# Routing stage: the bias behind both deviations on GpSimd, and the choice of experts one pair of groups later on VectorE

### What does this kernel compute?

```python
out = _layernorm(x1 + ff, g2, beta2)
...
x = x + _L0_attn_ref(_layernorm(x, axis=-1), ...)
x = x + _L0_ffn_ref(_layernorm(x, axis=-1), ...)
...
gates = jnp.einsum('bsd,ed->bse', x, gate_w)
scores = jax.nn.sigmoid(gates.astype(jnp.float32))
sel_scores = scores + expert_bias
_, inds = jax.lax.top_k(sel_scores, K)          # K = 8 of E = 16
selected = jnp.take_along_axis(scores, inds, axis=-1)
selected = selected / selected.sum(axis=-1, keepdims=True)
selected = selected * ROUTE_SCALE
onehot = jax.nn.one_hot(inds, E, dtype=selected.dtype)
combine = jnp.einsum('bske,bsk->bse', onehot, selected)
```

### Which lines change?

In the routing stage GpSimd's round is reordered: the bias of pair i - 2 is added last, behind both deviations and behind the multiplication of kept scores, which now belongs to pair i - 3. VectorE runs `choose` and `combine` for pair i - 3 where it ran them for pair i - 2; the residual part `low` stays with pair i - 2. The loops get one more round.

```diff
-        LAST = 2
+        LAST = 3
...
                 for i in range(N2 + LAST):
-                    if in_range(i - 2):
-                        selection(i - 2)
                     if in_range(i):
                         deviation1(i)
                     if in_range(i - 1):
                         deviation2(i - 1)
+                    if in_range(i - 3):
+                        keep(i - 3)
                     if in_range(i - 2):
-                        keep(i - 2)
+                        selection(i - 2)
...
                     if in_range(i - 1):
                         outer_statistics(i - 1)
-                    if in_range(i - 2):
-                        choose(i - 2)
+                    if in_range(i - 3):
+                        choose(i - 3)
                     if in_range(i):
                         centre(i)
...
                     if in_range(i - 2):
                         low(i - 2)
-                        combine(i - 2)
+                    if in_range(i - 3):
+                        combine(i - 3)
```

### Where does the old version spend its time?

The page is one execution under the profiler, slowest core; times in us unless marked ns, Lnnn a source line. Parts: engine busy times, 40 slices in busy tenths (PEclk is TensorE's granted clock), DMA queues, the critical chain, the costliest instruction groups (busy, mean ns, idle before and its releaser), DMA issues.

```text
span 2130.5 us, 40727 instructions
## 1 busy us (share of the span) xinstructions
PE 1961.6 (92%) x15662; PEld 1503.8 (71%) x15712; DVE 1287.7 (60%) x3127; ACT 785.7 (37%) x1382; POOL 333.6 (16%) x617
## 2 busy tenths in 40 slices
PE   5899988889999986668999999999999999999998
PEld 3444444366666664447888888888888888888887
DVE  4777777726767675774555555555555555555554
ACT  2666666625554542332222222222222222222222
POOL 4555555211212111330000000000000000000000
PEclk9999999979999995558999999999999999999999
DMA  5455455110101001100000000000000000000002
GB/s 168 146 151 155 139 158 149 27 39 22 32 22 32 22 12 55 35 20 16 16 16 16 16 1 16 16 16 16 1 16 16 16 1 16 16 16 1 1 11 70
DMA packets 67951, 90.74 MB, mean 43 GB/s; under 512 B 10288, under 2 KB 44208, under 8 KB 67504
## 3 DMA queue, kind: packets, MB, share of 16 engines
q1 hardware_dynamic: 46256, 50.25, 8.1%
q10 hardware_dynamic: 21504, 37.88, 5.5%
HBM read 73.00 MB, written 14.73 MB: 41 GB/s over the span
## 4 chain that ended last, share of the span: by engine, by line
PE 54%; issue 0%; DVE 0%; DVEq 0%
PE y_ps L1633 18%; PE gate_ps L1618 18%; PE up_ps L1618 18%; DVE q_all L1700 0%; DVEq L1591 0%
## 5 line engine op out<-in xcount | busy, mean ns | idle before, releaser
L1658 ACT ACTIVATE silu<-gate_ps 128x512 f32<-128x512 f32 x272 | 162.7, 598 | 844.0 <-PE gate_ps L1618 844.0
L1684 DVE TENSOR_TENSOR h<-up_ps,silu 128x512 f32<-128x512 f32 x272 | 188.1, 692 | 452.7 <-PE up_ps L1618 452.7
L1633 PE MATMUL y_ps<-w_hi,h_hi 128*128 128x256 f32 x1088 | 307.6, 283 | 1.6 <-issue 1.6
L1633 PE MATMUL y_ps<-w_lo,h_hi 128*128 128x256 f32 x1088 | 307.4, 283 | 0.0
L1633 PE MATMUL y_ps<-w_hi,h_lo 128*128 128x256 f32 x1088 | 307.4, 282 | 0.0
L1700 DVE SCALAR_TENSOR_TENSOR q_all<-y_ps,comb_all,q_all 128x256 f32<-128x256 f32 x544 | 237.8, 479 | 73.0 <-PE y_ps L1633 72.2
L490 DVE TENSOR_REDUCE top<-s_ps 128x1 f32<-128x257 f32 x512 | 196.8, 415 | 85.9 <-PE s_ps L240 85.3
L1633 PEld LDWEIGHTS y_ps<-w_hi,h_hi 128*128 128x128 f32 x1088 | 207.7, 191 | 7.7 <-issue 1.8
L1633 PEld LDWEIGHTS y_ps<-w_lo,h_hi 128*128 128x128 f32 x1088 | 207.4, 191 | 6.7
L1633 PEld LDWEIGHTS y_ps<-w_hi,h_lo 128*128 128x128 f32 x1088 | 208.1, 191 | 0.0
L359 ACT ACTIVATE probs<-t_ps 128x512 f32<-128x512 f32 x256 | 153.3, 603 | 91.9 <-PE t_ps L249 56.5
(11 more groups left out here) (216 smaller groups left out, 3090.5 us busy)
## 6 DMA issues: line engine op xcount, KB each, us to landing
ctx_sb<-in_ctx_t ACTq DMA_DIRECT2D x32, 1028.0 KB, 6.6
raw<-in_experts SPq DMA_DIRECT2D x17, 768.0 KB, 4.2
parts_scratch<-kv_parts SPq DMA_DIRECT2D x96, 64.5 KB
k_stack<-parts_scratch SPq DMA_DIRECT2D x64, 96.8 KB
x_sb<-in_x ACTq DMA_DIRECT2D x32, 128.0 KB, 3.0
x_c<-in_x SPq DMA_DIRECT2D x16, 256.0 KB, 2.8
x_scratch<-x_b SPq DMA_DIRECT2D x16, 256.0 KB, 2.2
x_f<-x_scratch SPq DMA_DIRECT2D x16, 256.0 KB, 2.7
```

Source lines behind the costliest of these rows:

```text
L1633: mm = nc.tensor.matmul(y_ps[j % 2][:, c, :], hp[:, 2 * (j % 2) + half, P * c:P * (c + 1)], wp[:, e % 2, 2, half, :], start=(i == 0), stop ...
L1658: nc.scalar.activation(silu[:, u % 2], gate_ps[u % 2][:], ACT.Silu).then_inc(s["silu_out"], 1)
L1684: nc.vector.tensor_tensor(h[:, u % 2], up_ps[u % 2][:], silu[:, u % 2], ALU.mult).then_inc(s["h_out"], 1)
```

### How fast was the old version?

| what | value |
|---|---|
| median of 3 runs | 2127.76 us (2125.51 to 2131.55) |
| the profiled execution's own time | 2132.29 us |
| span of the profiled execution | 2130.5 us |
| TensorE busy | 1961.6 us, 92% |
| VectorE busy | 1287.7 us, 60% |
| ScalarE busy | 785.7 us, 37% |
| GpSimd busy | 333.6 us, 16% |
| mean granted TensorE clock | 0.943 |

### What was expected?

The prediction took GpSimd's wait for the score to bound the routing stage at 8.10 us per pair, then TensorE at 6.6 to 6.7 us. 14.5 x 1.47 = 21.3 us; 2127.8 - 21.8 = 2106 us, range 2099 to 2113.

### Did it help?

New time over old: 0.9872, so faster.

| kernel | median | lowest to highest |
|---|---|---|
| before | 2126.67 us (4 runs) | 2125.51 to 2131.55 |
| after | 2101.27 us (4 runs) | 2095.33 to 2103.85 |

The ratio of after to before is 0.9872, with a 95% interval from 0.9845 to 0.9899: faster by 1.3%. The page of the profile after answers to the table of before; its profiled execution took 2103.85 us.

A forecast was written before the change was run, and what follows sets the result against it.

The forecast's parts named there:

- The ring through GpSimd's bias: Routing stage: GpSimd stands at the bias for the previous pair's score, about 5.0 us each, setting 8.10 us per pair.
- the ring is spread over two rounds: Routing stage: with the bias behind the deviations, the wait for the score about halves, to some 4 us per pair.
- TensorE's order binds next: Routing stage after the change: TensorE's round, first transpose to end of next feed matmuls, takes 6.63 us.
- VectorE is close behind: Routing stage after the change: VectorE's 8.10 us round less its waits of 1.34 and 0.61 us leaves 6.15 us.
- 14 to 15 steady rounds: Routing stage: some 14 to 15 rounds in steady state, counted as 14.5 x 1.47 = 21.3 us gained.
- the ends: Ends of the routing stage: expected to add or take a microsecond or so.
- It would end slower: GpSimd's small operations stretch, or it stands for VectorE's choice: shift 0.5 us later per round, 7 us, 2135 us; chance 0.02.

### Why was the prediction nearly right?

The main cause of the gain: GpSimd works its list in order, and with the bias of one pair's scores ahead of the next pairs' deviations it stood about 5.0 us per round for the score, in the last 1.8 us of which statistics that it could have used lay ready. Normalisation, gates and the next score hung on those deviations, so that score, bias, deviations, normalisation, transposes, gates and score again made a ring of 8.10 us. The change took that ring apart and at the same time kept VectorE from closing a new one. Both parts are needed: with the bias moved alone a round took 7.80 us, with the choice made a pair later alone 7.90 us, with both 6.56 us; the stage, from its first feed matmuls to the experts' first matmul, took 133.13, 138.05 and 115.74 us, and 140.22 us before. Savings of 7.09 and 2.17 us alone make 24.48 us together, because each part opens one ring and leaves the other closed.

How long the deviations stood can be read from one round of each trace (start, duration, engine, operation, wait ahead of it). The kernel before:

```profile
879.46 0.15 DVE L1477 BATCH_NORM_AGGREGATE mean_var_f<-stats_f 128x2 f32<-128x6 f32 x1
...
880.38 0.15 DVE L1501 BATCH_NORM_AGGREGATE mean_var_h<-stats_h 128x2 f32<-128x6 f32 x1
...
881.45 0.25 POOL L1362 TENSOR_TENSOR select<-score,gate_bias_f 128x32 f32<-128x32 f32 x1 [4.96 <-ACT score L1454]
...
881.66 0.20 POOL L1340 TENSOR_TENSOR var_eps_f<-mean_var_f,eps 128x2 f32<-128x2 f32 x1
...
884.18 0.20 POOL L1356 TENSOR_TENSOR shift_h<-minus_h,rstd_h 128x2 f32<-128x2 f32 x1
```

and the kernel after:

```profile
874.86 0.15 DVE L1477 BATCH_NORM_AGGREGATE mean_var_f<-stats_f 128x2 f32<-128x6 f32 x1
...
875.09 0.20 POOL L1340 TENSOR_TENSOR var_eps_f<-mean_var_f,eps 128x2 f32<-128x2 f32 x1 [3.66 <-DVE mean_var_f L1477]
...
875.78 0.15 DVE L1501 BATCH_NORM_AGGREGATE mean_var_h<-stats_h 128x2 f32<-128x6 f32 x1
...
877.10 0.48 POOL L1356 TENSOR_TENSOR shift_h<-minus_h,rstd_h 128x2 f32<-128x2 f32 x1
```

Before, GpSimd began the first deviation's add (`var_eps_f`) at 881.66 us, right behind the bias, though its statistics had been done at 879.61 and those of the second deviation at 880.53; the shift, the last thing that ScalarE's normalisation needs, was done at 884.38, 3.85 us behind the second statistics. After, the add began 0.08 us behind its statistics, and the shift was done at 877.58, 1.65 us behind the second ones at 875.93. GpSimd still stands 3.66 us per round, but for statistics that have only just been made. In the Trainium skill's page "PSUM — Partial Sum Buffer", section "Engine vs sequencer instructions", the queues of ScalarE, VectorE and GpSimd are called strict FIFO. The trace of the kernel before agrees: ready work began 2.05 us late, behind an operation whose input was missing.

Point by point:

- *The ring through GpSimd's bias sets 8.10 us per pair.* Right. With that order kept and only VectorE's work moved, GpSimd's wait of 5.0 us per round stayed, and so did all but 0.2 us of the round.
- *Without it the ring is spread over two rounds, some 4 us per pair.* Not measured: in no run was that ring the longest, so its length stays an estimate.
- *TensorE's order binds next, at 6.6 to 6.7 us.* Right; 6.56 us, since the next transposes begin 2.00 us behind the start of the feed matmuls and not 2.07, their whole duration. Moving TensorE's two transposes of the next feed's input into a wait of its own round, and ScalarE's copy of them ahead of the score, brought the round to 6.11 us. With the chain of statistics, deviations and normalisation setting the pace it would have stayed at 6.56 us.
- *VectorE is close behind, at 6.15 us.* Right; 6.11 us in the run in which VectorE had no wait left.
- *14 to 15 steady rounds at 1.47 us give 21.3 us, and the ends add or take a microsecond or so.* The count was about right, and the gain per round too small. From the first pair's transposes to the last pair's there are 15 steps. Thirteen fell from 8.10 to 6.56 us, 1.54 us each and 20.0 us together. The last two, in which TensorE has no feed left to do, fell from 8.10 to 5.62 and from 6.73 to 4.94 us, 2.48 and 1.79 us. That makes 24.3 of the 24.48 us. The step that missed is the one that gave every round the gain which TensorE's full order allows: without feeds that order does not bind, and these two rounds gave 4.27 us where twice 1.47 us had been counted. Filling gave nothing, 17.59 and 17.58 us. So 21.8 us was forecast where the stage gave 24.48 us, and 2106 us where 2101.27 us was measured.
- *It would end slower if GpSimd's operations stretched beside a fuller VectorE, or if GpSimd stood for VectorE's choice.* It did not happen in the sum. The shift's multiplication grew from 0.20 to 0.48 us, but the two short operations ahead of it shrank from 0.47 and 0.44 to 0.20 us each, and in the steady rounds GpSimd waits for statistics alone.

### What carries over to other kernels?

On an engine that works its list in order, look at which wait stands first in its round: an operation that waits for the end of a long chain does not belong ahead of one that starts the next. Move its consumers with it, or the engine that consumes it takes over the wait; here either half of the move gave at most 7.1 us of 24.5. And price filling and draining rounds by themselves, with what will bind there: an engine that sets the pace of the steady rounds may have less to do in them.

### What did the runs show of the hardware?

The same small GpSimd operation on 128x2 elements took about 0.20 us, or 0.38 to 0.48 us where VectorE's centring ran beside it (the `yn` instructions, which read two tensors from SBUF). In the kernel before, the add and the subtraction on the second statistics began at 882.60 and 883.03 us, inside the centring (882.54 to 883.41), and took 0.47 and 0.44 us; the subtraction ended at 883.47, 0.06 us behind the centring. In the kernel after it was the shift, begun at 877.10 inside the centring of 876.65 to 877.53, that took 0.48 us; it ended at 877.58, 0.05 us behind it. With only the choice made a pair later, the add and the subtraction began at 884.55 and 884.70 us, behind the centring (882.88 to 883.75), and took 0.20 us each, while the first deviation's add fell beside it and took 0.38 us. In the Trainium skill's page "SBUF — State Buffer", section "Who interferes with whom", a VectorE instruction with two inputs from SBUF contends with a GpSimd instruction that reads SBUF, through a shared pair of ports that is an exclusive lock. The traces agree with it in which operations grow and in where they end; no run here changed the overlap and nothing else.

TensorE's granted clock was 0.50, the 1.2 GHz level, over the twelve rounds in every kernel, at 8.10 as at 6.11 us per round; TensorE's busy time in them stayed at 65 to 66 us. The faster rounds bought no faster clock.
